# Causal attention: the next chunk's maxima weighted 8 to 5 towards the passed tiles

**Profiler page.** One profiled execution on the slowest core, in us unless ns is written; L12 is line 12 of the kernel. 1 busy time (PEld: TensorE's weight loads), 2 busy tenths in 40 slices (PEclk: granted clock), 3 DMA queues, 4 the chain that ended last, 5 costly groups with the idle time before them and its releaser, 6 DMA issues. The chain is left out here.

```text
span 3807.2 us, 65854 instructions
## 1 busy us (share of the span) xinstructions
PE 3254.3 (85%) x23031; PEld 1440.8 (38%) x23031; DVE 2444.5 (64%) x4118; ACT 1976.2 (52%) x3961; POOL 1482.6 (39%) x795
## 2 busy tenths in 40 slices
PE   4999999526885899999999986599999998969998
PEld 2323332315773232232322254122222222647776
DVE  5878896563114778778788455466666672655665
ACT  2777777331112256666666744156666665523443
POOL 2000000353222231434325240377878777415553
PEclk7989998757996799999999888699999999969999
DMA  1000000286772100100000030100000000347445
GB/s 58 12 14 11 14 8 4 90 302 244 229 240 75 31 16 7 26 5 18 18 5 9 1 109 23 31 18 10 23 10 23 9 10 24 109 145 246 84 82 118
DMA packets 163212, 239.03 MB, mean 63 GB/s; under 512 B 35859, under 2 KB 132826, under 8 KB 155994
## 3 DMA queue, kind: packets, MB, share of 16 engines
q1 hardware_dynamic: 142698, 209.40, 17.4%
q0 software_dynamic: 19056, 24.88, 3.7%
q10 hardware_dynamic: 1152, 0.79, 0.1%
HBM read 136.44 MB, written 68.92 MB: 54 GB/s over the span
## 5 line engine op out<-in xcount | busy, mean ns | idle before, releaser
L1262 DVE TENSOR_REDUCE a_part_max<-a_wb 128x1 f32<-128x512 f32 x1024 | 641.5, 683 | 110.3 <-PE a_wb L1348 101.1
L1814 DVE TENSOR_REDUCE a_part_max<-a_mx 128x2 f32<-128x1024 f32 (+1 forms) x416 | 473.3, 1180 | 264.7 <-PE a_mx L1915 264.7
L1748 ACT ACTIVATE a_e<-a_sc 128x512 f32<-128x512 f32 (+1 forms) x832 | 451.3, 594 | 231.6 <-PE a_sc L1895 225.1
L748 DVE TENSOR_REDUCE xa_part_max<-xa_mx 128x2 f32<-128x802 f32 x512 | 469.7, 985 | 103.4 <-PE xa_mx L845 102.5
L1719 POOL TENSOR_TENSOR a_part_sum<-a_part_sum,a_e 128x2048 f32<-128x2048 f32 x112 | 509.0, 4545 | 53.5 <-ACT a_e L1748 43.4
L1206 ACT ACTIVATE a_e<-a_sc 128x512 f32<-128x512 f32 x640 | 349.4, 601 | 337.7 <-PE a_sc L1373 333.0
L692 ACT ACTIVATE xa_e<-xa_sc 128x512 f32<-128x512 f32 (+1 forms) x832 | 445.8, 596 | 114.1 <-PE xa_sc L832 106.3
L1348 PE MATMUL a_wb<-a_ks,a_qs 96*128 96x512 f16 x1024 | 405.3, 402 | 25.4 <-DVEq L1289 9.5
L1895 PE MATMUL a_sc<-a_qs,a_ks 97*128 97x512 f16 (+1 forms) x832 | 277.3, 397 | 15.5 <-DMA a_qs<-a_neg_max 7.0
L868 PE MATMUL xa_po<-xa_e,xa_v 128*32 128x256 f32 (+1 forms) x3328 | 274.0, 402 | 7.4 <-ACT xa_oc L735 2.6
L1151 POOL TENSOR_TENSOR a_em<-a_e,a_later 128x512 f32<-128x512 f32 x64 | 81.0, 1266 | 459.2 <-ACT a_e L1206 371.9
(11 more groups left out here) (397 smaller groups left out, 5187.9 us busy)
## 6 DMA issues: line engine op xcount, KB each, us to landing
experts_w_up<-in_we SPq DMA_DIRECT2D x32, 1024.0 KB, 6.5
wall<-expert_halves SPq DMA_DIRECT2D x18, 1088.0 KB, 9.8
experts_w_down<-in_we SPq DMA_DIRECT2D x32, 512.0 KB, 6.1
a_qs<-a_stage SPq DMA_DIRECT2D x360, 32.0 KB, 1.8
moe_xr<-sorted_rows SPq DMA_DIRECT2D x79, 136.5 KB, 2.1
a_ks<-a_stage SPq DMA_DIRECT2D x336, 32.0 KB, 1.9
choose_whole<-in_wm SPq DMA_DIRECT2D x18, 544.0 KB, 9.0
expert_halves<-choose_cut SPq DMA_DIRECT2D x18, 544.0 KB, 7.9
```

The source lines that it names most:

```text
L748: dve.tensor_reduce(part_max[:, 2 * h:2 * h + 2, t, c], src[:, :, :mxw], AX.X, ALU.max).then_inc(m_taken, 1)
L1262: dve.tensor_reduce(part_max[:, j, t, k:k + 1], src[:, :mxw], AX.X, ALU.max).then_inc(unit_taken, 1)
L1748: act.activation(e[:r, m % ering, j, :], src[:r, :], ACT.Exp, scale=scale).then_inc(s_taken, 1)
L1814: dve.tensor_reduce(dst, src, AX.X, ALU.max).then_inc(m_taken, 1)
```

**Old kernel.**

| what | value |
|---|---|
| measured time, median of 3 | 3826.64 us (3819.09 to 3826.94) |
| profiled execution: time, span | 3808.98 us, 3807.2 us |
| TensorE busy in the span | 85% |
| VectorE busy | 64% |
| ScalarE busy | 52% |
| GpSimd busy | 39% |

**Task.**

```python
a = jax.nn.softmax(jnp.einsum('bhsd,bhtd->bhst', q, k) * D ** (-0.5), axis=-1)
if causal:
    mask = (jnp.arange(t)[None, :] > jnp.arange(s)[:, None]).astype(a.dtype)
    a = a * mask          # keeps the keys that are later than the query
o = jnp.einsum('bhst,bhtd->bhsd', a, v)
```

**Change tried.** One line: the weight of a passed tile goes from 5 to 8, that of a kept tile from 8 to 5. The list of units and their order stay the same; only the tile beside which each unit is issued changes. Chunk 0 of each group has no passed tiles, and nothing moves there. The other attentions have weights of their own, which stay.

```diff
@@ attention_stacked @@
     NSC = 3
-    PASSED_WORK, TILE_WORK = 5, 8
+    PASSED_WORK, TILE_WORK = 8, 5
     LEAD = 2
```

**Predicted.** VectorE and ScalarE were taken to bound passed tiles, TensorE kept ones. 97 us added among passed tiles minus 65 us returned among kept ones gave about 32 us more: 3858 us, range 3825 to 3895.

**Effect.** Slower: a run takes 0.78% more time than it did.

The changed kernel takes 3854.91 us (median of 4 executions, 3852.93 to 3856.46) against 3822.86 us before (median of 4, 3813.30 to 3826.94). The ratio is 1.0078, with a 95% interval of 1.0055 to 1.0101, so about 21 to 39 us more.

The account below looks back on a forecast made before the run.

Parts of the forecast that it names:

- VectorE and ScalarE both full among passed tiles: Passed tiles before the change: VectorE busy 4.97 and 4.82 us of 5, ScalarE 5.00, TensorE with little real work.
- the moved units are paid in VectorE's time: Passed tiles: each received unit costs a maximum of 0.68 us on VectorE, which has hardly a gap; 112 us in all.
- The cost among passed tiles: Passed tiles: 112 us of added maxima, some 15 us of it fitting into gaps, so about 97 us added.
- 164 moved units: Kept to passed tiles: 12, 17 and 12 units move in chunks 1 to 3, 41 per group, 164 in all.
- the price: Passed tiles: a received unit costs one maximum of 0.68 us on VectorE; 164 x 0.68 = 112 us.
- the projection of the queries: Starts of passed stretches: it holds VectorE back, leaving gaps that take some 15 us of the added maxima, an estimate.
- The return among kept tiles: Kept tiles: each unit given up returns 0.40 us, 65 us in all; at least 36 us from matmul starts alone.
- 50 to 80 were expected: Kept tiles, old weights, matmuls halved beside maxima: 50 to 80 us less if TensorE paces them; rival under 20 us less.
- TensorE is busy for all of 5 us: Kept tiles before the change: TensorE busy 5.00 us of 5, VectorE 4.06, ScalarE 2.17, so TensorE was taken as the bound.
- The extra over a matmul: Kept tiles: 0.40 us per unit counted against 0.22 us per matmul, as TensorE's maxima sometimes wait for buffers VectorE still reads.
- The way to the other side: Kept tiles return nearly 0.6 us a unit (98 us), passed tiles' slack takes half (56 us); about 3785 us; chance faster 0.12.
- The clock: Passed tiles, changed kernel, scores issued twice: if the clock caused the loss, they shorten 30 us or more; no chance given.

**Why the prediction came out, and which terms of it were off.**

- **The main cause.** The change moves 151 units from kept to passed tiles, those that the mask drops. A unit is one matmul on TensorE into a PSUM buffer and one row maximum over it on VectorE. Among passed tiles VectorE was already 62, 81 and 87% busy in chunks 1, 2 and 3 (second group of heads); with the added units it is busy for 85 to 89% and sets the pace. Passed tiles went from 269.4 to 346.7 us, kept ones from 647.5 to 610.4: 40.2 us net of an attention of 917 us. With every maximum read over half its columns, and nothing else changed, the two weightings differ by 2.8 us there, and the medians of the whole kernels by 10.5 us with the old weights faster, with executions that overlap (3760.76 to 3787.41 us with the new weights, 3768.16 to 3778.58 with the old). So VectorE's time per maximum, in the place where it lies, makes most of the difference.
- **Mechanism.** Three PSUM buffers take the units' matmuls. Among passed tiles TensorE's next unit now waits until VectorE has read one, every 0.60 us, and the scores of the tile wait behind the unit in TensorE's order, so ScalarE idles (29.5 us before, 85.5 us after). The forecast called VectorE and ScalarE both full among passed tiles before the change. It was mostly ScalarE that set the pace there: halving every maximum of the kernel before shortened its passed tiles by only 7.5 us (269.4 to 261.9), where the same halving takes 64.3 us off those of the changed kernel. The forecast that the moved units are paid in VectorE's time held.
- **The forecast time** was 3858 us and the measured one 3854.91, and that it is so close is partly luck: the cost and the return were both put too high, and the errors largely cancel, as one is taken from the other. The cost among passed tiles was put at 97 us and measured 77.3 us. One error is the count: it took 164 moved units, but the last group's chunk 3 has no next chunk and carries none; its 12 passed tiles take 29.72 us in both kernels. The schedule moves 151 maxima. The other is the price: 0.68 us is how long one maximum's record lasts, but records overlap, and back to back the pitch is 0.60 us. 151 x 0.60 = 91 us, less 77 leaves 14 us for gaps. The forecast assumed 15 us, at the projection of the queries, and VectorE's waits for that projection did fall, from 25.8 to 13.8 us.
- **The return among kept tiles** was put at 65 us, 0.40 us a unit, and measured 37.1 us, which is 37.1 / 151 = 0.25 us. This is near the 0.22 us of a matmul, but TensorE alone isn't shown to set it. Halving that matmul in the kernel with halved maxima shortened kept tiles by 26.0 us where 50 to 80 were expected, with a lower clock (0.96) and with ScalarE held for 28.8 us by GpSimd's add. With halved maxima the moved units gave back only 17.7 us. So the forecast's reading that TensorE is busy for all of 5 us in a window of kept tiles overstated how firmly TensorE binds there. The extra over a matmul was to come from fewer waits for VectorE; TensorE's waits for the row maxima did fall, from 14.6 to 9.4 us, but its waits for GpSimd, which on the tiles that cross the diagonal first multiplies the weights by the mask, rose from 8.1 to 18.9 us in their place, which the forecast left out. GpSimd's running add doesn't bind in either weighting: half of it, 2.36 us instead of 4.5, left kept tiles at 643.5 and 610.5 us. How much of the missing return is due to the mask stays open, as no run shortened it.
- **Busy shares and waits.** The Trainium skill, page Perfetto Trace Analysis, section Identifying the Most-Contended Engine, says that TensorE's matmul busy share is a poor measure of its headroom, while for VectorE occupancy is a fair one. This case agrees on TensorE: it was busy in 95% of the kept and 93% of the passed time before, which doesn't tell the two kinds apart. VectorE's share did not by itself tell where a unit would be paid in full, either: in the second group it was 62, 81 and 87% in the passed stretches and 77 and 88% in the kept ones of chunks 1 and 2. What each engine waits for did.
- **The way to the other side** assumed that the passed tiles would take half of the maxima into slack and the kept ones return 0.6 us each. Slack took some 14 of 91 us, the kept tiles returned 0.25 us a unit: neither half held.
- **The clock** was a rival raised by the result: TensorE's granted clock in the passed stretches fell from 0.95 to 0.87. With the passed tiles' scores issued twice it was 0.98, yet the stretches took 353.2 us and the kernel 3869.30 us. So the lower clock is not where the 77.3 us went.

The attention's 40.2 us come from one profiled pair and the kernel's 32 us from medians of 4. That pair is 47.5 us apart as a whole, and 4.1 us of it lie ahead of the attention's first exponential, where nothing was changed; single executions of the kernel before range from 3808.68 to 3835.14 us. So the two don't contradict each other.

**What to carry to other kernels.**

When filler work is spread beside a main loop, weigh each kind of iteration by the room of the engine that finishes the filler (here VectorE's maximum), not by how little TensorE has to do there, and look on the side that gives the filler up for the wait that comes next (here GpSimd's mask). Price a moved unit by its pitch where it lands and by the measured return where it leaves, and count units over the real schedule, with its ends. A stretch without filler in the same trace is a free control.

**What the runs showed of the hardware.**

- VectorE's maxima over PSUM overlap in the records: 0.68 us each by the record, 0.60 us apart when nothing else holds them. A sum of durations overstates their cost by about an eighth.
- In these traces a lower granted clock cost time in some stretches and nothing visible in others. Chunk 3's passed stretch, paced by VectorE, took 40.57 us at 0.92, and 40.45 us at 1.00 with its scores issued twice. The kept stretch of chunk 2 in the kernel before took 35.81 us at 0.86 in the first group and 32.47 us at 1.00 in the second, for the same instructions.
- GpSimd's add may fill several kept tiles in a row (4.5 us each) and still cost nothing visible: halved, it moved neither weighting's sums by more than 4 us. With the units' maxima and matmuls halved, which makes the tiles faster, ScalarE waited 28.8 us among kept tiles for the same add.
